# A new order of the vector and Pool work in a fused attention kernel, two constants as tensors, and the merge of the local heads one chunk earlier on TensorE

## The chip, the cores and the metric

One core of one Trainium2 chip. The metric is the device time of one execution in microseconds (us), as the median of several runs. Engines: PE is TensorE, DVE is VectorE, ACT is ScalarE, Pool is GpSimd, SP is SyncE, which here only issues DMAs.

## The reference, cut to what matters

Two blocks, each with a residual. First, causal attention with 16 heads of 8 over 16 sequences of 512 tokens; then two layers of a local transformer (8 heads of 64, windows of 64 with the window before) on the same tokens.

```python
x = x + attn(layernorm(x))                 # 16 heads, causal, rotary, softmax, @ wo.T
y = layernorm(x)
for l in range(2):
    h = shift_token(y)
    q, k, v = split(h @ wqkv[l])           # 8 heads of 64
    q = l2norm(q) * qs ; k = l2norm(k) * ks ; q, k = rotary_xpos(q, k)
    y = y + local_attention(q, k, v) @ wo[l]
    h = layernorm(shift_token(y)) * lg + lb
    a, g = split(h @ w1[l] + b1[l])
    y = y + (a * gelu(g)) @ w2[l] + b2[l]
x = x + y
```

`l2norm` divides by `max(norm, 1e-12)`, and the normalisations add 1e-5 to a variance: these are the two constants that the change turns into tensors.

## The kernel before

The kernel is written engine by engine, with semaphores by hand; the order in each engine's program is the order in the code. Each engine walks the same bodies `i` (one pair of sequences each) and in a body the same 16 *slots* `s`; a slot is one tile of 128 tokens of the local block (2 layers x 2 lanes x 4 tiles). There are 8 bodies with tiles, after two that only fill the pipeline. Three stages of different pairs run in one body: the local block of pair `i`, the causal attention of pair `i + 1`, and the projections of pair `i + 2`.

In each slot six *chunks* of the causal attention (`attention_step(s, 0)` to `(s, 5)`) are threaded between the steps of the local tile. A chunk is: scores on PE for the row maxima (`scores_max`, L587), the maxima on DVE (`row_maxima`, L977), scores on PE for the exponential (`scores_exp`, L600 and L602), the exponential on ACT (L1190). The maxima of all chunks use one PSUM bank and the exponentials another, so PE can write the next chunk only when DVE, or ACT, is done with the one before. Chunks 1 and 4 have two pieces each.

The steps of the local tile that matter here, with the engine and the line:

- `scores` on PE (L725, L734) give `maxima` on DVE (L1019 the maximum `nm`, L1022 the difference `PX`); odd slots then have `values` of the causal attention on PE (L645).
- `turn_o`, `project_qk` (L699) and `merge` (L786) on PE: the merge adds the heads of the tile before through `wo`; `add_heads` on DVE (L1048, `Z`) takes its result.
- `unit_heads(s+1)` on DVE (L1012, `QN`) multiplies the rotated q and k of the next tile (`RC`) by their inverse norms (`inv`). Both are single buffers, so that Pool may begin `over_norms(s+2)` (L1408, `inv`, a power) only after it. Behind it Pool does the cosine part (L1386, `RC`), the sine part in two halves (L1397, `RS`), their sum (L1403), then the root and the normalisation of the tile before (L1378, L1414, L1417).
- `norms(s+3)` on DVE: the sum of squares (L1029, `ss`) and its clamp (L1032). It waits for the `inv` that Pool makes in this slot, since `ss` is single too.
- `tokens`, `shifted_tokens`, `tile_moments` on DVE: statistics of the tile (L1053, L1058, L1063, L1064), and the variance plus 1e-5 (L1066, `veps`).
- `over_sums` on DVE (L1036, L1039, `ON`): the heads over their sums. PE's `scores` of the next slot wait for it (`on_ready`), since both use the same two banks.
- Even slots have the second half of a feed-forward piece: `ups` on PE, `gate_up` on DVE (L1076, `G`), `down` on PE (L828), `add_mlp` on DVE (L1084, and in the second layer the residual `XR`, L1089). Odd slots have its first half, `gates` and `last_chunk` (L810), whose gelus are on ACT, and `heads_over_sum` on DVE (L987, L990).
- The projections of the pair after next have steps in some slots, on DVE `next_cos` (L941), `next_sin` (L947 and the sum L949), `next_rest` (L953) and `next_low` (L957), on PE L567 and L572. `first_normalise` and `next_normalise` on Pool (L1342 with a power ahead) come twice each in a body.

## Time and profile before

| | |
|---|---|
| median of 3 runs | 2443.89 us (2443.87 to 2459.32) |
| the profiled execution | 2439.99 us, of which the span of the core is 2438.2 us |
| granted TensorE clock | 0.98 of full speed in the mean |
| PE busy | 2153.6 us (88% of the span) |
| Pool busy | 1773.9 us (73%) |
| DVE busy | 1763.4 us (72%) |
| ACT busy | 1553.0 us (64%) |

The span is what the profiler saw between the first and the last instruction; 1.8 us of the execution lie outside it. A busy time says how long an engine had an instruction, not that anything waited for it: where several engines are at 64 to 88% and hand work to each other, the waits and the order in time tell more. In the rows below `[0.52 <-DVE nmax L977]` reads: idle for 0.52 us ahead of this instruction, ended by DVE's instruction at line 977.

### The profile page before, as it was taken

The page shows a single profiled execution, that of the slowest core. Times are in us where ns is not written, and L with a number is a line of the kernel's source. Part 1 is how long each engine was busy: PE and PEld are TensorE (multiplying, and loading weights), DVE is VectorE, ACT ScalarE, POOL GpSimd, SP SyncE. Part 2 cuts the span into 40 slices and gives each one's busy share as a digit, 9 for nine tenths or more (in the row PEclk, how much of TensorE's full clock was granted, in tenths as well). Part 3 has the DMA queues.
Part 4 walks back from the last instruction along what each step waited for, and adds up shares of the span by engine and source line. Part 5 has one row for each costly group of instructions (what it writes and reads, how often), then busy time and mean ns, then how long its engine had stood idle before and what let it go on. Part 6 is the DMA issues. An engine that isn't in the chain of part 4 may idle for free.

```text
span 2438.2 us, 55022 instructions
## 1 busy us (share of the span) xinstructions
PE 2153.6 (88%) x20736; PEld 1447.8 (59%) x20736; DVE 1763.4 (72%) x4632; ACT 1553.0 (64%) x2510; POOL 1773.9 (73%) x1615
## 2 busy tenths in 40 slices
PE   4887899899999989998999999999899999988886
PEld 1444566665666666665666656666566666665654
DVE  4766777787777877788777777778777777666653
ACT  1445666676676667666766766766676667765553
POOL 2126768787777868787686777878787778788882
PEclk9999999999999999999999999999999999999997
DMA  4222121121212111121112112121121211111110
GB/s 138 65 66 54 40 53 49 44 59 45 57 37 60 52 46 49 48 59 46 49 49 59 44 45 58 33 64 51 39 51 47 60 48 36 25 32 27 28 25 23
DMA packets 115081, 119.56 MB, mean 49 GB/s; under 512 B 31945, under 2 KB 88054, under 8 KB 114818
## 3 DMA queue, kind: packets, MB, share of 16 engines
q1 hardware_dynamic: 114818, 116.04, 18.2%
q8 instruction: 167, 2.74, 0.5%
q14 instruction: 96, 0.79, 0.1%
HBM read 55.96 MB, written 20.97 MB: 32 GB/s over the span
## 4 chain that ended last, share of the span: by engine, by line
PE 38%; DVE 21%; ACT 14%; POOL 13%; issue 11%; DMA 1%; SPq 1%; ACTq 0%; DVEq 0%; POOLq 0%
PE ps L734 4%; PE ps L645 4%; POOL inv L1408 4%; DVE ps L977 4%; PE ps L554 4%; PE ps L828 3%; DVE nm L1019 3%; PE ps L587 3%; DVE ss L1029 3%; PE ps L712 3%; PE ps L600 2%; PE ps L567 2%; ACT PT L1190 2%; PE ps L810 2%; PE ps L819 2%
## 5 line engine op out<-in xcount | busy, mean ns | idle before, releaser
L977 DVE CUSTOM_DVE_ANT_0 ps<-ps,causal 128x512 f32<-128x512 f32 (+3 forms) x1024 | 492.4, 506 | 328.3 <-PE ps L587 322.3
L1408 POOL TENSOR_TENSOR inv<-ss,nhalf 128x16 f32<-128x16 f32 x128 | 377.7, 2950 | 394.0 <-DVE QN L1012 394.0
L1190 ACT ACTIVATE PT<-ps 128x512 f32<-128x512 f32 (+1 forms) x768 | 409.1, 536 | 352.5 <-PE ps L602 349.8
L587 PE MATMUL ps<-KA,QA 72*128 72x512 bf16 (+3 forms) x1024 | 275.1, 311 | 77.1 <-DVE nmax L977 72.9
L1397 POOL TENSOR_TENSOR RS<-RAW,rot 128x512 f32<-128x512 f32 x256 | 319.9, 1271 | 0.0
L1403 POOL TENSOR_TENSOR RC<-RC,RS 128x1024 f32<-128x1024 f32 x128 | 300.9, 2351 | 18.4
L600 PE MATMUL ps<-QA,KA 75*128 75x512 bf16 (+3 forms) x1024 | 286.8, 306 | 27.8 <-ACT PT L1190 26.0
L1386 POOL TENSOR_TENSOR RC<-RAW,rot 128x1024 f32<-128x1024 f32 x128 | 307.9, 2405 | 0.0
L1019 DVE TENSOR_REDUCE nm<-ps 128x8 f32<-128x1024 f32 x128 | 156.4, 1222 | 119.3 <-PE ps L734 119.3
L699 PE MATMUL ps<-wqkv,ZT 128*128 128x512 f32 x512 | 241.9, 595 | 0.0
L587 PEld LDWEIGHTS ps<-KA,QA 72*128 72x128 bf16 x1024 | 96.4, 100 | 235.3 <-DVE nmax L977 142.4
L1249 ACT COPY V_odd<-ps 128x512 f32<-128x512 f32 x128 | 75.0, 586 | 233.6 <-PE ps L712 232.1
L1029 DVE TENSOR_REDUCE ss<-SQ 128x16 f32<-128x1024 f32 x128 | 155.7, 1217 | 72.5 <-POOL inv L1408 65.5
L602 PE MATMUL ps<-causal_t,identb 128*128 128x128 bf16 x1024 | 200.9, 222 | 0.0
L1225 ACT ACTIVATE PX<-PX 128x1024 f32<-128x1024 f32 x128 | 136.5, 1067 | 54.8 <-DVE PX L1022 54.1
L600 PEld LDWEIGHTS ps<-QA,KA 75*128 75x128 bf16 x1024 | 101.0, 99 | 115.8 <-ACT PT L1190 64.7
L645 PE MATMUL ps<-PT,V 128*32 128x512 f32 (+3 forms) x2048 | 153.4, 440 | 9.1 <-DVE X L1003 2.9
L1022 DVE TENSOR_TENSOR PX<-ps,nm 128x1024 f32<-128x1024 f32 x128 | 156.7, 1224 | 4.4
L1012 DVE TENSOR_TENSOR QN<-RC,inv 128x1024 f32<-128x1024 f32 x128 | 156.5, 1223 | 0.0
L828 PE MATMUL ps<-w,G 128*128 128x128 f32 (+1 forms) x768 | 110.8, 297 | 44.8 <-DVE G L1076 44.8
L734 PEld LDWEIGHTS ps<-KT,QT 64*64 64x64 f32 x4096 | 114.3, 136 | 56.7 <-issue 56.7
L751 PE MATMUL ps<-V_even,PT 128*64 128x65 f32 x2048 | 147.2, 225 | 0.4
(122 smaller groups left out, 5304.9 us busy)
## 6 DMA issues: line engine op xcount, KB each, us to landing
V_even<-V_odd SPq DMA_DIRECT2D x256, 130.0 KB, 2.6
QA<-parts SPq DMA_DIRECT2D x192, 96.0 KB
KA<-parts SPq DMA_DIRECT2D x192, 96.0 KB
parts<-qkp SPq DMA_DIRECT2D x32, 384.0 KB, 3.5
X_next<-in_x SPq DMA_DIRECT2D x16, 256.0 KB, 3.1
X<-in_x SPq DMA_DIRECT2D x16, 256.0 KB, 2.9
x_kept<-X SPq DMA_DIRECT2D x16, 256.0 KB, 3.8
XR<-x_kept SPq DMA_DIRECT2D x32, 128.0 KB, 2.9
```

The lines of the kernel that those rows point to most:

```text
L587: last = pe.matmul(dst[:, c0:c0 + w], QA[e][0:QK_ROWS, h % UNIT, qt * P:(qt + 1) * P], KA[e][0:QK_ROWS, h % UNIT, 0:w], start=True, stop=True)
L600: pe.matmul(dst[:, c0:c0 + w], KA[e][0:ROWS, h % UNIT, kt * P:(kt + 1) * P], QA[e][0:ROWS, h % UNIT, kt * P:S], start=True, stop=False)
L645: last = pe.matmul(a_ps[32 * n:32 * (n + 1), kt * P:S], V1[z][:, kt, h * VW:h * VW + 32], PT1[:, n, c0:c0 + w], start=(kt == 0), stop=(kt ...
L699: mm = pe.matmul(ps[:, w, :], ZT[z][:, tt * P:(tt + 1) * P], wqkv[:, l, w * INNER:(w + 1) * INNER], start=True, stop=True)
L977: ins = v.tensor_tensor_reduce(for_max(i, x)[:, c0:c0 + w], for_max(i, x)[:, c0:c0 + w], causal[:, S - w:S], -1.0, -NEG, ALU.add, ALU.min, ...
L1019: v.tensor_reduce(nm[:, :], blocks, AX.X, ALU.max, negate=True).then_inc(max_ready.sem, 1)
L1029: v.tensor_reduce(ss[:, :], SQ.rearrange("p (h e) -> p h e", e=E2), AX.X, ALU.add).then_inc(ss_sum.sem, 1)
L1190: a.activation(PT1[:, h % UNIT, c0:c0 + w], for_exp(i, x)[:, 0:w], ACT.Exp, scale=SCALE1).then_inc(exped.sem, 1)
L1386: g.tensor_tensor(RC.rearrange(heads, w=2, h=H2), RAW[m % 2].rearrange(heads, w=2, h=H2), rot[:, l, tt, 0, :, :].unsqueeze(2).to_broadcast ...
L1397: ins = g.tensor_tensor(turned[:, w, :, :, :], by_half[:, w, :, :, :], table[:, w, :, :].unsqueeze(1).to_broadcast([P, H2, 2, E2 // 2]), A ...
L1403: g.tensor_tensor(RC, RC, RS, ALU.add).then_inc(added.sem, 1)
L1408: g.tensor_tensor(inv[:, :], ss[:, :], nhalf[:, :], ALU.pow).then_inc(inv_ready.sem, 1)
```

## The change

Five edits, in the order of the diff below:

1. Two new SBUF tensors, `tiny` (1e-24) and `eps` (1e-5), filled on Pool at the start. The clamp of the sums of squares (L1032) and the addition to the variances (L1066, L931) are `tensor_tensor` with these instead of `tensor_scalar` with a constant.
2. On PE `merge(s - 1)` stands ahead of chunk 1 instead of behind it.
3. On DVE `add_heads` stands ahead of chunk 1, `unit_heads` behind it, and `next_low` behind chunk 2. `norms` and `shifted_tokens` stand behind `gate_up` and `heads_over_sum`. `next_cos(1)` stands at the start of its slot, ahead of `maxima`.
4. The sum L949 is split off `next_sin` as `next_sum`; in slots 4 and 12 it stands at the slot's end.
5. On Pool `first_normalise(0)` stands at the end of slot 8 instead of slot 7, and SP's load of the next rows, which waits for it, in slot 10 instead of 8.

```diff
+        tiny = sb("tiny", [P, 2 * H2])
+        eps = sb("eps", [P, NT])
...
-        N_MADE = LANES + 9
+        N_MADE = 2 * LANES + 9
...
-                    if s == 8 and lives(i, 1):
+                    if s == 10 and lives(i, 1):
                         sp.wait_ge(*past(ln_out.sem[0], ln_out.at(later(i, 1), 1)))
                         load_first(1, 1)
...
                         project_qk(s + 3)
-                    attention_step(s, 1)
                     if tile_in(i, s - 1):
                         merge(s - 1)
+                    attention_step(s, 1)
                     attention_step(s, 2)
...
-                v.tensor_scalar(veps[:, :], mv[:, :, 1], EPS, None, ALU.add).then_inc(done.sem[z], 1)
+                v.tensor_tensor(veps[:, :], mv[:, :, 1], eps[:, :], ALU.add).then_inc(done.sem[z], 1)
...
                 v.tensor_tensor(rope_s[:, :], a_ps, sin1[:, :], ALU.mult).then_inc(roped.sem[z], 1)
+
+            def next_sum(n, z, w):
                 v.wait_ge(*past(roped.sem[z], roped.at(n, 2 * w + 2)))
                 v.tensor_tensor(rope_t[:, :], rope_t[:, :], rope_s[:, :], ALU.add).then_inc(rope_sum.sem[z], 1)
...
-                    v.tensor_scalar(ss[:, :], ss[:, :], 1e-24, None, ALU.max).then_inc(ss_ready.sem, 1)
+                    v.tensor_tensor(ss[:, :], ss[:, :], tiny[:, :], ALU.max).then_inc(ss_ready.sem, 1)
...
-                    v.tensor_scalar(veps[z][:, tt:tt + 1], mv[z][:, tt, 1:2], EPS, None,
+                    v.tensor_tensor(veps[z][:, tt:tt + 1], mv[z][:, tt, 1:2], eps[:, 0:1],
                                     ALU.add).then_inc(tile_var.sem, 1)
...
+                    if s % 8 == 4 and lives(i, 2):
+                        next_cos(two, z, 1)
                     if tile_in(i, s):
                         maxima(s)
                     attention_step(s, 0)
+                    if tile_in(i, s - 1):
+                        add_heads(s - 1)
+                    attention_step(s, 1)
                     if tile_in(i, s + 1):
                         unit_heads(s + 1)
+                    attention_step(s, 2)
                     if s % 8 == 4 and lives(i, 2):
-                        next_cos(two, z, 1)
                         next_low(two, z, 0)
                     if s % 8 == 6 and lives(i, 2):
                         next_low(two, z, 1)
-                    attention_step(s, 1)
-                    if tile_in(i, s - 1):
-                        add_heads(s - 1)
-                    attention_step(s, 2)
...
                     attention_step(s, 3)
-                    if tile_in(i, s + 3):
-                        norms(s + 3)
-                    if tile_in(i, s - 1):
-                        shifted_tokens(s - 1)
                     if b:
                         gate_up(p, 0)
                         gate_up(p, 1)
                     if s % 2 and unit_in(i, (s + 17) // 2):
                         heads_over_sum((s + 17) // 2)
+                    if tile_in(i, s + 3):
+                        norms(s + 3)
+                    if tile_in(i, s - 1):
+                        shifted_tokens(s - 1)
                     if tile_in(i, s - 1):
                         tile_moments(s - 1)
...
                         next_sin(two, z, 0)
+                        next_sum(two, z, 0)
+                    if s % 8 == 4 and lives(i, 2):
+                        next_sum(two, z, 1)
...
+            g.memset(tiny[:, :], 1e-24).then_inc(made, 1)
+            g.memset(eps[:, :], EPS).then_inc(made, 1)
...
-                    if s == 7 and lives(i, 1):
+                    if s == 8 and lives(i, 1):
                         first_normalise(later(i, 1), 0)
```

What this moves is shown at three places of slot 7 of a body in the middle, an odd slot without steps of the pair after next. First PE, from the q and k projection (`wqkv`, `ZT`) on; `wo`, `OT` is the merge, `KA`, `QA` a piece of the scores for the maxima, `QA`, `KA` one for the exponentials. Before:

```order
L699 MATMUL ps<-wqkv,ZT 128x512 x2
L587 MATMUL ps<-KA,QA 128x384
L587 MATMUL ps<-KA,QA 128x128
L600 MATMUL ps<-QA,KA 128x384
L602 MATMUL ps<-causal_t,identb 128x128
L600 MATMUL ps<-QA,KA 128x128
L602 MATMUL ps<-causal_t,identb 128x128
L786 MATMUL ps<-wo,OT 128x128 x4
L587 MATMUL ps<-KA,QA 128x256
L600 MATMUL ps<-QA,KA 128x256
L602 MATMUL ps<-causal_t,identb 128x128
```

The same place of the changed kernel (its line numbers are higher by 2):

```order
L701 MATMUL ps<-wqkv,ZT 128x512 x2
L788 MATMUL ps<-wo,OT 128x128 x4
L589 MATMUL ps<-KA,QA 128x384
L589 MATMUL ps<-KA,QA 128x128
L602 MATMUL ps<-QA,KA 128x384
L604 MATMUL ps<-causal_t,identb 128x128
L602 MATMUL ps<-QA,KA 128x128
L604 MATMUL ps<-causal_t,identb 128x128
L589 MATMUL ps<-KA,QA 128x256
L602 MATMUL ps<-QA,KA 128x256
L604 MATMUL ps<-causal_t,identb 128x128
```

The merge has moved from between chunks 1 and 2 to ahead of both, and chunk 2 now follows chunk 1 at once.

Second DVE, from chunk 0 to chunk 2 (`ps,nmax` is a piece of a chunk, `QN` the unit heads, `Z` the added heads). Before:

```order
L977 ISA ps,nmax<-ps,causal 128x512
L977 ISA nmax 128x1
L1012 TENSOR_TENSOR QN<-RC,inv 128x1024
L977 ISA ps,nmax<-ps,causal 128x384
L977 ISA nmax 128x1
L977 ISA ps,nmax<-ps,causal 128x128
L977 ISA nmax 128x1
L1048 TENSOR_TENSOR Z<-ps,Z_first 128x128
L977 ISA ps,nmax<-ps,causal 128x256
```

And of the changed kernel:

```order
L981 ISA ps,nmax<-ps,causal 128x512
L981 ISA nmax 128x1
L1052 TENSOR_TENSOR Z<-ps,Z_first 128x128
L981 ISA ps,nmax<-ps,causal 128x384
L981 ISA nmax 128x1
L981 ISA ps,nmax<-ps,causal 128x128
L981 ISA nmax 128x1
L1016 TENSOR_TENSOR QN<-RC,inv 128x1024
L981 ISA ps,nmax<-ps,causal 128x256
```

The unit heads and the added heads have changed places around chunk 1.

Third DVE between chunks 3 and 4 of the same slot (`ss` the sums of squares and their clamp, `stats`, `mv`, `veps` the tile's moments, `rec`, `MG` the heads of the causal attention over their sums). Before:

```order
L1029 TENSOR_REDUCE ss<-SQ 128x16
L1032 TENSOR_SCALAR ss<-ss 128x16
L1058 BN_STATS stats<-XN 128x6
L987 RECIPROCAL rec<-ps 128x16
L990 TENSOR_TENSOR MG<-ps,rec 128x4x32
L1063 COPY spare<-nhalf 128x1
L1064 BN_AGGR mv<-stats 128x2
L1066 TENSOR_SCALAR veps<-mv 128x1
L977 ISA ps,nmax<-ps,causal 128x384
```

And of the changed kernel:

```order
L991 RECIPROCAL rec<-ps 128x16
L994 TENSOR_TENSOR MG<-ps,rec 128x4x32
L1033 TENSOR_REDUCE ss<-SQ 128x16
L1036 TENSOR_TENSOR ss<-ss,tiny 128x16
L1062 BN_STATS stats<-XN 128x6
L1067 COPY spare<-nhalf 128x1
L1068 BN_AGGR mv<-stats 128x2
L1070 TENSOR_TENSOR veps<-mv,eps 128x1
L981 ISA ps,nmax<-ps,causal 128x384
```

The sums of squares stand behind the heads over their sums, and both constants have become second inputs from SBUF.

## Rows read from the trace of the kernel before

**Rows 1.** Waits by engine and line: us in total, times, longest.

```profile
POOL inv L1408 <- DVE QN L1012: 394.0, 92, 8.6
...
PE ps L587 <- DVE nmax L977: 72.9, 116, 3.9
```

**Rows 2.** Line L1019, one per slot, in three stretches: durations, first and last start.

```profile
L1019 DVE TENSOR_REDUCE nm<-ps x17: 1211/1224/1225, 789.7 to 1072.8; 128x8 f32<-128x1024 f32 x17
...
L1019 DVE TENSOR_REDUCE nm<-ps x11: 1214/1224/1225, 1929.2 to 2094.0; 128x8 f32<-128x1024 f32 x11
...
L1019 DVE TENSOR_REDUCE nm<-ps x7: 1218/1224/1225, 2094.0 to 2185.5; 128x8 f32<-128x1024 f32 x7
```

**Rows 3.** Timeline of PE in slots 2 and 3: start us, us, engine, line.

```profile
822.89 1.10 PE L734 MATMUL ps<-KT,QT 64*64 64x128 f32 x32
...
824.87 1.88 PE L699 MATMUL ps<-wqkv,ZT 128*128 128x512 f32 x4
827.27 0.39 PE L587 MATMUL ps<-KA,QA 72*128 72x384 bf16 x2 [0.52 <-DVE nmax L977]
...
827.84 1.11 PE L786 MATMUL ps<-wo,OT 128*128 128x128 f32 x8
...
838.58 0.59 PE L725 MATMUL ps<-band,identb 128*128 128x512 bf16 x2
839.10 1.10 PE L734 MATMUL ps<-KT,QT 64*64 64x128 f32 x32
...
843.37 1.88 PE L699 MATMUL ps<-wqkv,ZT 128*128 128x512 f32 x4
```

**Rows 4.** Timeline of DVE in slot 2.

```profile
827.07 1.22 DVE L1012 TENSOR_TENSOR QN<-RC,inv 128x1024 f32<-128x1024 f32 x1
828.20 0.56 DVE L977 CUSTOM_DVE_ANT_0 ps<-ps,causal 128x384 f32<-128x384 f32 x1
...
832.20 1.22 DVE L1029 TENSOR_REDUCE ss<-SQ 128x16 f32<-128x1024 f32 x1
833.45 0.27 DVE L1032 TENSOR_SCALAR ss<-ss 128x16 f32<-128x16 f32 x1
...
834.84 0.16 DVE L1066 TENSOR_SCALAR veps<-mv 128x1 f32<-128x1 f32 x1
834.90 0.68 DVE L941 TENSOR_TENSOR rope_t<-ps,cos 128x512 f32<-128x512 f32 x1
...
836.23 0.20 DVE L1036 RECIPROCAL rec<-ps 128x8 f32<-128x8 f32 x1
836.46 0.69 DVE L1039 TENSOR_TENSOR ON<-ps,rec 128x512 f32<-128x512 f32 x1
```

**Rows 5.** Timeline of Pool in slot 2.

```profile
828.43 2.92 POOL L1408 TENSOR_TENSOR inv<-ss,nhalf 128x16 f32<-128x16 f32 x1 [3.32 <-DVE QN L1012]
831.32 2.36 POOL L1386 TENSOR_TENSOR RC<-RAW,rot 128x1024 f32<-128x1024 f32 x1
833.64 2.50 POOL L1397 TENSOR_TENSOR RS<-RAW,rot 128x512 f32<-128x512 f32 x2
```

**Rows 6.** Timeline in slots 4 and 5: DVE with two SBUF inputs beside Pool.

```profile
870.96 2.35 POOL L1403 TENSOR_TENSOR RC<-RC,RS 128x1024 f32<-128x1024 f32 x1
...
871.53 2.33 DVE L949 TENSOR_TENSOR rope_t<-rope_t,rope_s 128x512 f32<-128x512 f32 x1
...
882.63 2.92 POOL L1408 TENSOR_TENSOR inv<-ss,nhalf 128x16 f32<-128x16 f32 x1 [6.96 <-DVE QN L1012]
...
885.21 0.69 DVE L953 TENSOR_TENSOR rope_s<-rope_t,qkp 128x512 f32<-128x512 f32 x1
```

**Rows 7.** Lines L949, L1032: durations in ns, min/median/max, first and last start.

```profile
L949 DVE TENSOR_TENSOR rope_t<-rope_t,rope_s x32: 691/693/2332, 23.5 to 1870.2; 128x512 f32<-128x512 f32 x32
...
L1032 DVE TENSOR_SCALAR ss<-ss x128: 175/878/3462, 192.8 to 2364.7; 128x16 f32<-128x16 f32 x128
```

**Rows 8.** Groups by line: busy us, mean ns of one, idle before.

```profile
L1342 POOL TENSOR_SCALAR XN_next<-X_next,mv_next,rstd_next 128x128 f32<-128x128 f32 x64 | 61.8, 978 | 0.0
```

## The prediction, as it was made before the run

> **What bounds the kernel now.** I read the waits first, then the start of each slot, then one even and one odd slot on PE, DVE and Pool side by side. The waits show a loop and no single full engine. Pool's longest wait is for DVE's unit heads before it may start the next inverse norms, 394.0 us in 92 waits, and PE waits 72.9 us for maxima ahead of the next chunk [rows 1]. Idle time of Pool costs nothing in itself; it says that Pool follows DVE. The starts of L1019 give the length of a slot: 16 slots of a body in the middle take 283.1 us (1072.8 - 789.7), the first ten slots of the seventh body, which has no projections of a later pair, take 164.8 us, and the next six, where the chunks run out, 91.5 us [rows 2]. In slot 2 PE's scores end at 823.99 (822.89 + 1.10); the projection L699 starts at 824.87, and chunk 1 starts at 827.27 after PE has stood 0.52 us for the maxima of chunk 0; the merge follows it at 827.84 [rows 3]. In slot 3 the scores end at 840.20, and `values` pushes L699 to 843.37 [rows 3], so there chunk 1 has no such wait. DVE does the unit heads at 827.07, ahead of chunk 1 at 828.20 [rows 4], and Pool's power starts 0.14 us after they end [rows 5].
>
> **PE: the merge ahead of chunk 1.** I count from the end of the scores. L699 keeps PE some 1.8 us, the merge 0.95 (1.11 with the tail that overlaps the next work) [rows 3]. In an even slot chunk 1 starts at 0.88 + 1.8 + 0.95 = 3.6 us (before: 3.3, with the stall of 0.52, which goes). In an odd slot it starts at 3.17 + 1.8 + 0.95 = 5.9, and I take 5.8, as L699's last part also overlaps. What is late next is chunk 2: nothing stands between the two any more, and it needs the maxima of chunk 1, which come 0.39 after the start of the matmuls (one matmul's length, [rows 3]) and 0.87 for two pieces on DVE (828.20 to the end of the second) [rows 4], so about 1.4 us after chunk 1. The merge used to fill that time. So the stall is moved, not removed: none gained in even slots, about 0.4 lost in odd ones.
>
> **DVE and Pool: the chain behind chunk 1.** With T the start of chunk 1 on PE: its maxima end at T+1.3; the unit heads, now behind them, take 1.22 and end at T+2.5 [rows 4]; Pool's power starts 0.15 later and takes 2.92, to T+5.55 [rows 5]. DVE's chunks 2 and 3, `gate_up` and the heads over their sums lie beside that. `norms` needs this power (single `ss`), so the sum of squares, 1.22 [rows 4], runs from T+5.6 to T+6.8, while Pool has begun L1386, which lasts 2.36 to T+7.9, and then the two halves of L1397, 1.25 each [rows 5].
>
> Now the two constants. Before, the clamp takes 175 ns at best, 878 ns in the median, 3462 at most [rows 7]: it waits for Pool. The addition L1066 took 0.16 [rows 4]. After the edit both have two inputs in SBUF, and DVE instructions of that form do wait: L949 started at 871.53 inside L1403 (870.96 to 873.31) and took 2.33 instead of 0.69, ending one L949 after Pool's instruction, less 0.14 [rows 6, 7]. Under Pool's power L953, of the same form, took its plain 0.69 [rows 6]. No row shows such an instruction under L1386 or L1397, so the wait there is bounded by nothing (as under L1408) and by the rest of Pool's instruction (as under L1403). I take the latter: L1386 and L1397, like L1403, stream two long inputs. The clamp then ends when L1386 does, T+7.9, and not at 6.95. Statistics and copies take 0.65, and `veps` meets the first half of L1397 and ends with it, at T+9.1.
>
> The Trainium skill's page "SBUF — State Buffer", section "Who interferes with whom", says that a DVE instruction with two SBUF inputs contends with any GpSimd instruction that reads SBUF. The rows agree for L1403 and not for the power, which reads SBUF too; by the page alone the sum would be the same, since what stands beside the clamp is L1386.
>
> Behind `veps`: chunk 4 with two pieces 0.87, T+9.95; L1036 and L1039 0.9 (836.23 to 837.15) [rows 4], T+10.8. That frees the banks, and PE's next scores take 1.6 (838.58 to 840.20) [rows 3]: T+12.4. So an even slot takes 3.6 + 12.4 = 16.0, an odd one 5.8 + 12.4 = 18.2, a pair 34.2, eight pairs 273.6.
>
> **Extras of a body.** Slots 4, 6, 8 and 10 turn the half piece behind `add_mlp` ahead of the next scores: I estimate 0.95 each, 3.8. In slots 2, 4, 10 and 12 a projection step of 0.68 [rows 4] stands ahead of chunk 4: 2.8. In slots 3, 5, 11 and 13 a projection on PE stands behind chunk 5, of which 0.6 shows: 2.4. Smaller turns and a late DVE behind slot 14: 1.5. In slot 9 Pool has `first_normalise`, now at the end of slot 8, and `next_normalise` in a row; each is four times 0.978 [rows 8] and a power and copy of 1.2, together 10.2 us, of which some 1.9 are more than its slack. Sum 12.4. A body: 273.6 + 12.4 = 286.0 against 283.1, +2.9.
>
> It holds gains that pay for most of the loss: L949 no longer stands 1.64 us in the middle of slots 4 and 12 [rows 6, 7], the 3.4 us clamps of some slots become one end of L1386, `next_cos` hides under PE's scores, and `down` finds its input ready. Memsets and SP's later load I cost at nothing: the load has four slots to its reader; were the cover gone it would cost a load of some us per body.
>
> **Sum.** Six bodies with all stages, +2.9 each: +17. Seventh body, ten slots: 5 x 34.2 + 0.95 x 3 = 173.9 against 164.8 [rows 2]: +9. Its other six slots and the last body have no maxima; there the unit heads wait for the merge, about 1 us later per slot, part of it hidden: I take +8 for the six, of bounds 0 and 15, and +5 for the last body, of bounds -5 and 18. Together +39 on the profiled 2440.0: 2479. The median lies 3.9 above that execution: 2483, I say 2482. A difference under 1% (24 us) is about what a measurement of this kernel cannot tell from none.
>
> **Rivals.** *The small instructions do not wait* (the other side). A tensor_tensor of 16 or 1 elements may slip in where a long one does not. Then `veps` is done at T+7.7, the banks are free at T+9.4, 1.4 earlier in even slots; in odd ones PE's own work ends at about T+10.1 and 0.7 is gained. 8 x 2.1 = 17 a body at most; as the extras on PE stay, I take 11, thus 286 - 11 - 283 = -8 a body, -50 in six, and the last two bodies come out even: 2390. It decides if L1036 and L1070 of the new kernel show some 0.2 us. For it speaks L953 [rows 6], against it L949 [rows 7]. The Trainium skill's page "VectorE: DVE Perf Modes", section "Mode 2×_2P — use both read ports for one tensor", gives that mode to instructions with one tensor alone; by this rule the clamp would lose the reason for its wait, and the time would be this one. The row on L949 speaks against it.
>
> *Only the clamp waits.* One element per lane is read at once; `veps` then ends at T+8.7, about 0.45 earlier: 16 x 0.45 = 7 a body, -43 in six: 2440, no change that can be told.
>
> *The clamp loses the port again and again.* The longest clamps before, 3.46 us [rows 7], stood over two ends of Pool's instructions. If that becomes the rule, 1.25 more in half the slots of seven bodies: +70, 2552.
>
> **Chances.** Forecast 0.55, small ones free 0.20, clamp alone 0.18, port lost 0.07. My estimates of overlap leave the forecast some 30 us each way, 2450 to 2515, so that a third of it lies within 1%. The range goes from 2388, the first rival, to 2528. Faster: 0.19 and a little of the third, 0.22; slower: 0.36 of the forecast, the last rival and a rest, 0.45; same 0.33.
>
> **What would show it.** Right: Pool's power starts 2 us later in even and 4 in odd slots behind the start of the slot; L1036 ends with Pool's L1396 and L1070 with its L1407, around 1 us each; PE shows a wait for maxima at chunk 2 and none at chunk 1; body length near 286. Wrong: L1036 and L1070 near 0.2 us; slots shorter than 16 us in even places; or ACT, not DVE, ending the wait for the scores.

## The result, and the profile after

The changed kernel takes 2466.36 us in the median of 13 runs (2461.05 to 2477.95), the kernel before 2450.59 us in 13 runs beside them (2440.86 to 2460.13). The ratio is 1.0071, with a 95% interval of 1.0049 to 1.0094: slower, by less than 1%. 2482.0 us were forecast, in a range of 2388 to 2528. The profiled execution took 2462.75 us, with a span of 2461.0 us against 2438.2 before.

The busy times of the changed kernel: DVE has 81 us more than before, PE 6 more, Pool 32 less.

```profile
PE 2159.6 (88%) x20736; PEld 1449.2 (59%) x20736; DVE 1844.7 (75%) x4632; ACT 1557.6 (63%) x2510; POOL 1742.0 (71%) x1617
```

The maxima of the tiles, one per slot, over the whole execution and in the three stretches of [rows 2]: nanoseconds of one (least, median, most), first and last start.

```profile
L1023 DVE TENSOR_REDUCE nm<-ps x128: 1208/1224/1227, 214.5 to 2422.6; 128x8 f32<-128x1024 f32 x128
...
L1023 DVE TENSOR_REDUCE nm<-ps x17: 1212/1224/1227, 788.2 to 1074.9; 128x8 f32<-128x1024 f32 x17
...
L1023 DVE TENSOR_REDUCE nm<-ps x11: 1214/1224/1225, 1934.6 to 2109.2; 128x8 f32<-128x1024 f32 x11
...
L1023 DVE TENSOR_REDUCE nm<-ps x7: 1210/1225/1226, 2109.2 to 2208.6; 128x8 f32<-128x1024 f32 x7
```

The same line over the whole execution of the kernel before:

```profile
L1019 DVE TENSOR_REDUCE nm<-ps x128: 1209/1224/1226, 224.2 to 2397.0; 128x8 f32<-128x1024 f32 x128
```

With [rows 2] this splits the 22.8 us between the two spans. The first tile starts 9.7 us earlier (214.5 against 224.2). Six full bodies take 1720.1 us (1934.6 - 214.5) against 1705.0: +15.1. The seventh body's first ten slots take 174.6 against 164.8: +9.8. Its last six take 99.4 against 91.5: +7.9. From there to the end of the span it is 252.4 (2461.0 - 2208.6) against 252.7: -0.3.

Slot 2 of a middle body, PE of the changed kernel. The scores end at 822.21, the merge stands ahead of chunk 1, chunk 1 starts 3.5 us behind the scores without a wait, and chunk 2 waits 0.45 us for the maxima. Before, the wait of 0.52 us stood at chunk 1 [rows 3].

```profile
821.11 1.10 PE L736 MATMUL ps<-KT,QT 64*64 64x128 f32 x32
...
824.81 1.05 PE L788 MATMUL ps<-wo,OT 128*128 128x128 f32 x8
825.71 0.38 PE L589 MATMUL ps<-KA,QA 72*128 72x384 bf16 x2
...
827.10 0.28 PE L589 MATMUL ps<-KA,QA 72*128 72x256 bf16 x1 [0.45 <-DVE nmax L981]
```

The same slot on Pool and then on DVE, to be laid beside [rows 4, 5]:

```profile
828.27 2.92 POOL L1418 TENSOR_TENSOR inv<-ss,nhalf 128x16 f32<-128x16 f32 x1 [2.71 <-DVE QN L1016]
831.16 2.37 POOL L1396 TENSOR_TENSOR RC<-RAW,rot 128x1024 f32<-128x1024 f32 x1
833.48 2.50 POOL L1407 TENSOR_TENSOR RS<-RAW,rot 128x512 f32<-128x512 f32 x2
```

```profile
826.90 1.22 DVE L1016 TENSOR_TENSOR QN<-RC,inv 128x1024 f32<-128x1024 f32 x1
...
830.27 0.87 DVE L1080 SCALAR_TENSOR_TENSOR G<-ps,b,G 128x256 f32<-128x256 f32 x2
831.29 1.22 DVE L1033 TENSOR_REDUCE ss<-SQ 128x16 f32<-128x1024 f32 x1 [0.15 <-POOL inv L1418]
832.54 1.01 DVE L1036 TENSOR_TENSOR ss<-ss,tiny 128x16 f32<-128x16 f32 x1
...
834.03 0.74 DVE L1070 TENSOR_TENSOR veps<-mv,eps 128x1 f32<-128x1 f32 x1
...
836.25 0.69 DVE L1043 TENSOR_TENSOR ON<-ps,rec 128x512 f32<-128x512 f32 x1
836.86 0.41 DVE L1088 TENSOR_TENSOR Z<-ps,Z 128x256 f32<-128x256 f32 x1
837.37 1.39 DVE L1093 TENSOR_TENSOR XR<-XR,Z 128x256 f32<-128x256 f32 x1
```

The clamp L1036 ends at 833.55, Pool's L1396 at 833.53. The addition L1070 ends at 834.77, the first half of Pool's L1407 at 834.73 (833.48 + 1.25). Over the whole execution 125 of 128 clamps end within 0.12 us of an end of L1396, and 123 of 128 additions within 0.12 us of an end of L1407. The durations by line:

```profile
L1036 DVE TENSOR_TENSOR ss<-ss,tiny x128: 174/1012/3446, 183.9 to 2393.4; 128x16 f32<-128x16 f32 x128
...
L1070 DVE TENSOR_TENSOR veps<-mv,eps x128: 158/732/1990, 243.2 to 2441.9; 128x1 f32<-128x1 f32 x128
```

The waits (us in total, times, longest). Against [rows 1] Pool waits more for the unit heads, PE more for maxima. New at the top is DVE's wait for the merge: `add_heads` now stands ahead of chunk 1, as the merge does. `down` on PE (L830) has hardly a wait for `gate_up` left.

```profile
POOL inv L1418 <- DVE QN L1016: 471.8, 118, 7.7
...
DVE Z L1052 <- PE ps L788: 166.4, 124, 3.4
...
PE ps L589 <- DVE nmax L981: 88.6, 146, 2.3
...
PE ps L830 <- DVE G L1080: 1.9, 2, 1.0
```

### The profile page after: what moved, and what is told of

It reads as the page before. It is cut to its first block, busy times and chain, and to the rows that moved or that the text cites. A ratio compares the mean times of both kernels' runs of the same rounds, so it can differ in the third digit from the quotient of the medians.

```text
span 2461.0 us, 55024 instructions
## 1 busy us (share of the span) xinstructions
PE 2159.6 (88%) x20736; PEld 1449.2 (59%) x20736; DVE 1844.7 (75%) x4632; ACT 1557.6 (63%) x2510; POOL 1742.0 (71%) x1617
## 3 DMA queue, kind: packets, MB, share of 16 engines
q1 hardware_dynamic: 114818, 116.04, 17.3%
## 4 chain that ended last, share of the span: by engine, by line
PE 42%; DVE 24%; POOL 16%; issue 8%; ACT 8%; DMA 1%; SPq 1%; DVEq 0%; POOLq 0%; ACTq 0%
POOL inv L1418 11%; PE ps L701 8%; PE ps L736 5%; PE ps L647 5%; PE ps L788 4%; DVE ss L1033 4%; PE ps L556 4%; DVE ps L981 4%; DVE QN L1016 4%; DVE ss L1036 3%; PE ps L589 3%; PE ps L727 3%; PE ps L602 2%; DVE ON L1043 2%; PE ps L812 1%
## 5 line engine op out<-in xcount | busy, mean ns | idle before, releaser
L1407 POOL TENSOR_TENSOR RS<-RAW,rot 128x512 f32<-128x512 f32 x256 | 319.3, 1270 | 0.0
L1413 POOL TENSOR_TENSOR RC<-RC,RS 128x1024 f32<-128x1024 f32 x128 | 302.3, 2362 | 18.6 <-POOL RS L1407 0.4
L1396 POOL TENSOR_TENSOR RC<-RAW,rot 128x1024 f32<-128x1024 f32 x128 | 303.1, 2368 | 0.0
L1023 DVE TENSOR_REDUCE nm<-ps 128x8 f32<-128x1024 f32 x128 | 156.4, 1222 | 111.7 <-PE ps L736 111.7
L788 PEld LDWEIGHTS ps<-wo,OT 128*128 128x128 f32 x1024 | 134.1, 191 | 63.0 <-issue 59.1
L736 PE MATMUL ps<-KT,QT 64*64 64x128 f32 x4096 | 151.0, 288 | 0.0
```

The lines of the kernel that those rows point to most:

```text
L736: mm = pe.matmul(ps[b * WIN:(b + 1) * WIN, 2 + s, j * P:(j + 1) * P], QT[half, j, b * WIN:(b + 1) * WIN], keys, start=False, stop=j == PAI ...
L1396: g.tensor_tensor(RC.rearrange(heads, w=2, h=H2), RAW[m % 2].rearrange(heads, w=2, h=H2), rot[:, l, tt, 0, :, :].unsqueeze(2).to_broadcast ...
L1407: ins = g.tensor_tensor(turned[:, w, :, :, :], by_half[:, w, :, :, :], table[:, w, :, :].unsqueeze(1).to_broadcast([P, H2, 2, E2 // 2]), A ...
L1413: g.tensor_tensor(RC, RC, RS, ALU.add).then_inc(added.sem, 1)
```

## The experiments

Twelve kernels were run, each against the kernel before on the same chip (its medians were 2437.6 to 2449.0 us). Ratios are to that kernel, with their 95% intervals.

| kernel | median us | ratio | interval |
|---|---|---|---|
| before, constants as tensors (edit 1 alone) | 2492.4 | 1.0190 | 1.0158 to 1.0222 |
| before, merge part alone (edit 2 and its share of edit 3) | 2539.7 | 1.0369 | 1.0343 to 1.0395 |
| before, steps of the later pair alone (edit 4 and their share of edit 3) | 2371.9 | 0.9730 | 0.9710 to 0.9751 |
| before, edit 5 alone | 2452.4 | 1.0059 | 1.0043 to 1.0075 |
| changed | 2466.4 | 1.0071 | 1.0049 to 1.0094 |
| changed, constants as scalars | 2431.2 | 0.9918 | 0.9892 to 0.9943 |
| changed, merge part undone | 2450.8 | 1.0012 | 0.9986 to 1.0038 |
| changed, both undone: the order alone | 2349.7 | 0.9647 | 0.9626 to 0.9669 |
| changed, scalars, unit heads first | 2397.1 | 0.9792 | 0.9764 to 0.9819 |
| changed, both constants on Pool | 2398.2 | 0.9843 | 0.9822 to 0.9864 |
| changed, two buffers for `ss` and `inv` | 2546.5 | 1.0452 | 1.0424 to 1.0479 |
| the order alone, constants on Pool | 2369.2 | 0.9674 | 0.9646 to 0.9702 |
| the order alone, constants on Pool, two buffers | 2341.8 | 0.9565 | 0.9538 to 0.9592 |

**The constants, put into the kernel before and taken out of the changed one.**

```diff
-                v.tensor_scalar(veps[:, :], mv[:, :, 1], EPS, None, ALU.add).then_inc(done.sem[z], 1)
+                v.tensor_tensor(veps[:, :], mv[:, :, 1], eps[:, :], ALU.add).then_inc(done.sem[z], 1)
...
-                    v.tensor_scalar(ss[:, :], ss[:, :], 1e-24, None, ALU.max).then_inc(ss_ready.sem, 1)
+                    v.tensor_tensor(ss[:, :], ss[:, :], tiny[:, :], ALU.max).then_inc(ss_ready.sem, 1)
...
-                    v.tensor_scalar(veps[z][:, tt:tt + 1], mv[z][:, tt, 1:2], EPS, None,
+                    v.tensor_tensor(veps[z][:, tt:tt + 1], mv[z][:, tt, 1:2], eps[:, 0:1],
```

> The kernel before with edit 1 alone. P: the addition to the variance grows from 0.154 us to some 0.7 us where it meets Pool's stream, the clamp stays near 0.9 us; up to 0.57 us a slot, 16 x 0.4 = 6 us a body, about +45 us: 2495 us, ratio 1.018 (1.010 to 1.025). R: the constants cost nothing, 2450 us, ratio 1.000 (0.997 to 1.003).

> The changed kernel with edit 1 undone: clamp and additions are tensor_scalar with a constant again, all else as changed. Theory P (the small tensor_tensor instructions wait for Pool's port, and these waits make the loss): the addition to the variance (was 0.725 us in the mean, 0.154 before the change) shrinks to about 0.16 us, the clamp stays near 0.9 us as it waited before too; 0.57 us come off DVE's chain ahead of chunk 4 in each slot, some 16 x 0.5 = 8 us a body, 50 us in all: about 2415 us, ratio to before 0.985 (0.98 to 0.99). Rival R (the new order makes the loss, by unit heads and inverse norms that come later): no change against the changed kernel, about 2466 us, ratio 1.007 (1.003 to 1.011).

Alone they cost 1.9%, as theory P says. In the changed kernel they cost 1.5 points (1.0071 to 0.9918); P had said 2.2, and the ratio lies just outside its range. R falls in both. By line, first in the changed kernel with scalars, then in the kernel before with tensors:

```profile
L1036 DVE TENSOR_SCALAR ss<-ss x128: 174/1008/3439, 185.6 to 2352.1; 128x16 f32<-128x16 f32 x128
...
L1070 DVE TENSOR_SCALAR veps<-mv x128: 153/154/155, 245.4 to 2400.9; 128x1 f32<-128x1 f32 x128
```

```profile
L1068 DVE TENSOR_TENSOR veps<-mv,eps x128: 159/389/1643, 251.7 to 2460.8; 128x1 f32<-128x1 f32 x128
```

The clamp waits for Pool in either form (1008 ns as a scalar, 1012 as a tensor). The addition of one element per lane never waits as a scalar. As a tensor it waits in 124 of 128 slots of the changed kernel, and in 86 of 128 of the kernel before with tensors. In the changed kernel the price of edit 1 is that of the addition, since the clamps are alike there. In the kernel before the clamp changes too: in slot 9 (mean of the second to sixth body) it grows from 1.0 to 3.1 us, and slots 1 and 9 take 5.0 of the 7.7 us by which a body grows.

P has the wait right, but not what it is worth. Between the profiles of the changed kernel with tensors and with scalars lie 41.0 us. By the starts of L1023, 16.9 of them are in the six full bodies (2.8 a body, where P had 8), 14.0 in the seventh and 12.6 in the last, and the fill loses 2.5. Counted from the end of PE's scores, slots 2, 4, 6, 7, 10 and 12 get shorter by 0.3 to 0.6 us with scalars; slots 3, 5, 11 and 13 do not. There PE's own work closes the slot. It holds a wait of 0.56 us for ACT's gelus, and PE comes to the next scores (L727) 0.74 us after DVE has freed their banks with L1043; slot 3 of the changed kernel:

```profile
854.91 1.09 PE L812 MATMUL ps<-XT_half,w 128*85 128x256 f32 x4 [0.56 <-ACT G L1270]
...
857.04 0.59 PE L727 MATMUL ps<-band,identb 128*128 128x512 bf16 x2
```

```profile
855.61 0.69 DVE L1043 TENSOR_TENSOR ON<-ps,rec 128x512 f32<-128x512 f32 x1
```

And slot 9 grows from 19.4 to 22.5 us with scalars, as Pool's power starts 1.7 us later behind chunk 1 there.

**The merge part, put into the kernel before, taken out of the changed one, and split.** On PE the merge stands ahead of chunk 1 or behind it, on DVE:

```diff
                     attention_step(s, 0)
-                    if tile_in(i, s + 1):
-                        unit_heads(s + 1)
+                    if tile_in(i, s - 1):
+                        add_heads(s - 1)
                     attention_step(s, 1)
-                    if tile_in(i, s - 1):
-                        add_heads(s - 1)
+                    if tile_in(i, s + 1):
+                        unit_heads(s + 1)
```

> The kernel before with the merge ahead of chunk 1 on PE, the heads' addition ahead of chunk 1 and the unit heads behind it on DVE, and nothing else. R: this is the loss: the norms stand ahead of gate_up here, so that DVE also waits for the later inverse norms with gate_up behind them; +2.9 us a body or more: 2475 us, ratio 1.010 (1.005 to 1.020). P: nothing, as the stall on PE only moves from chunk 1 to chunk 2 and the slot is closed by the waits for the port: 2450 us, ratio 1.000 (0.996 to 1.004).

> The changed kernel with the merge behind chunk 1 on PE, the unit heads ahead of chunk 1 and the heads' addition behind it on DVE, as before; the constants and the rest of the order as changed. R: the inverse norms start 2 us (even slots) and 4 us (odd) earlier again, and the loss of 15 us in six bodies and of 17 us in the seventh goes, while the shorter fill stays: about 2435 us, ratio 0.993 (0.985 to 0.998). P: the place of the unit heads is not what costs, since the norms meet Pool's stream either way: about 2466 us, ratio 1.006 (1.002 to 1.010).

Alone it costs 3.7%, far more than R had (2.0% at most). The waits of the kernel before with this part alone:

```profile
POOL inv L1408 <- DVE QN L1012: 528.2, 118, 9.5
...
DVE ss L1029 <- POOL inv L1408: 186.4, 119, 5.1
...
PE ps L828 <- DVE G L1076: 109.5, 63, 3.8
```

DVE's norms wait 186.4 us for the later power. `gate_up` stands behind them there, so PE's `down` waits 109.5 us in 63 slots; in the kernel before those two waits are 65.5 and 44.8 us. With edit 3's `gate_up` ahead of the norms they are 57.0 and 1.9 us in the changed kernel. Taking the merge part out of the changed kernel gains only 0.6% (1.0012, between the ranges of R and P). That is not its price there, as the next lines show.

With the merge part taken out something else goes wrong: the addition, still a `tensor_tensor` here, now meets Pool's long sum L1413 in 51 of 128 slots and ends with it. Its mean is 1.23 us then, not 0.72. One such slot of that kernel, DVE and then Pool:

```profile
820.92 1.99 DVE L1070 TENSOR_TENSOR veps<-mv,eps 128x1 f32<-128x1 f32 x1
```

```profile
820.56 2.34 POOL L1413 TENSOR_TENSOR RC<-RC,RS 128x1024 f32<-128x1024 f32 x1
```

So the two losses hide each other, and the next run takes both away.

**The order alone** (edit 3 without the merge part, and edits 4 and 5; both diffs above are taken back).

> Edits 3 (without the heads' addition and the unit heads), 4 and 5 alone: constants as scalars and the merge part as before, on top of the changed order of the rest. If the parts add up, the constants cost 35 us (run of the changed kernel with scalars: 2431 against 2466) and the merge part 16 us (2451 against 2466) in this order, and this kernel stands at 2466 - 35 - 16 = 2415 us, ratio 0.987 (0.982 to 0.991). Rival: the two losses are one and the same (with the merge back, the additions to the variance took 1.2 us instead of 0.7, so taking both away gains less or more than the sum): then 2431 us, 0.992 to 0.995, if the merge part costs nothing once the constants are scalars, or below 2405 us, if the longer waits with the merge back are what hid its gain.

It measured 0.9647, 3.5% faster than before and below what the sum of the parts gave: the case that the longer additions had hidden the gain of the merge part's going. The change therefore holds a gain of 3.5% and a loss of 4.2 points of ratio (0.9647 to 1.0071). On top of this order the constants alone cost 3.7 points (to 1.0012) and the merge part alone 2.7 (to 0.9918); together they cost less than their sum. In the old order the merge part cost 3.7 points; so the new one, with `gate_up` ahead of the norms, spares it about one.

To split the merge part, the unit heads were set back ahead of both, with the merge and the heads' addition still ahead of chunk 1 (scalars):

```diff
                     attention_step(s, 0)
+                    if tile_in(i, s + 1):
+                        unit_heads(s + 1)
                     if tile_in(i, s - 1):
                         add_heads(s - 1)
                     attention_step(s, 1)
-                    if tile_in(i, s + 1):
-                        unit_heads(s + 1)
```

> The changed kernel with scalars as constants, with the merge ahead of chunk 1 on PE and the heads' addition ahead of chunk 1 on DVE as changed, but the unit heads ahead of both, where they stood before. It tells apart what of the merge part costs (2431 us with it, 2350 without, constants as scalars in both). Theory U (the late unit heads, and the inverse norms and norms behind them): the power starts at 4.4 us of an even slot again and not at 6.0, and the time is that without the merge part, ratio 0.966 (0.960 to 0.972). Rival M (the merge on PE ahead of chunk 1 costs by itself, since PE stands ahead of chunk 2 and DVE waits for the merge with chunk 1 behind it): ratio 0.985 (0.978 to 0.992), though the power starts early.

0.9792 lies in M's range, at its lower end, and above U's, and the power does start at 4.4 us of an even slot. So both cost: 1.26 points are the late unit heads, 1.45 come with the early merge. PE's wait for maxima, in this kernel and in the order alone:

```profile
PE ps L589 <- DVE nmax L981: 135.7, 164, 3.8
```

```profile
PE ps L589 <- DVE nmax L981: 46.6, 81, 3.5
```

Slots 1 and 9 alone are longer by 1.6 and 3.8 us, of 7.9 us per body (means of the second to sixth). There the clamp waits over two ends of Pool's instructions: it takes 2.8 and 3.4 us, and 0.7 and 1.0 in the order alone. In slot 9 PE then stands 3.8 us for the maxima, and its granted clock falls to 1.2 GHz, the lower of its two levels, for part of the slot: 0.90 of full speed in the mean of slot 9, 0.98 in the order alone. So a part of what such a clamp costs is the clock. Such a clamp in slot 1 of the kernel before, DVE and then Pool:

```profile
816.22 3.46 DVE L1032 TENSOR_SCALAR ss<-ss 128x16 f32<-128x16 f32 x1
```

```profile
814.83 2.37 POOL L1386 TENSOR_TENSOR RC<-RAW,rot 128x1024 f32<-128x1024 f32 x1
817.15 2.50 POOL L1397 TENSOR_TENSOR RS<-RAW,rot 128x512 f32<-128x512 f32 x2
```

It passes over the end of L1386 (817.20) and that of the first half of L1397, and ends with the second at 819.68. In the second to sixth body such clamps over 2 us occur 6 times before and with edit 5 alone, 11 times with tensors alone and with the merge part undone, 10 times with the unit heads first, 3 times with the steps of the later pair alone, once in the changed kernel with scalars, and never in the changed kernel or in the order alone. Why one clamp waits over two ends and another, which starts equally long after L1386, does not (1.39 us here, 1.38 in the changed kernel, where the clamp took 1.01) no run shows.

**What in the order gains.** First the steps of the later pair alone (`next_cos(1)` ahead of `maxima`, `next_low` behind chunk 2, the sum split off as in edit 4):

> The kernel before with the steps of the later pair alone moved on DVE: next_cos(1) at the start of its slot, next_low behind chunk 2, the sum split off and at the slot's end in slots 4 and 12. Theory F1 (these steps make the shorter fill): the first maxima of a tile come 9 us earlier than in the kernel before (224 us of the span), and slots 4 and 12 lose about 1.6 us each, 3 us a body: 2450 - 9 - 20 = 2421 us, ratio 0.988 (0.983 to 0.993). Rival F2 (first_normalise in slot 8, or norms behind gate_up, shortens the fill): the first tile starts at 224 us as before, and only the slots 4 and 12 gain: 2430 us, ratio 0.992 (0.988 to 0.997).

0.9730, more than either theory. Slots 4 and 12 lose 3.8 and 2.8 us: the sum no longer waits in L1403, and `next_cos` stands under PE's scores. Slots 1, 6 and 14 lose 2.1, 1.5 and 0.9 more, where the clamps come out shorter (slot 1: 1.0 us in place of 3.46). The first tile starts at 221.1, so of F1's 9 us 3.1 are there.

In the six full bodies these steps are all that the order gains: they take 1643.4 us here, 1645.4 in the order alone, 1705.0 before. By the profiles the order alone is still 22.8 us shorter, and 18.1 of that lie in the last body. PE's granted clock is 0.96 of full speed there, 0.92 with these steps alone and 0.91 before, so that a part of it may be the clock. The one part of the order that was not run by itself is the move of `norms` and `shifted_tokens` behind `gate_up` and `heads_over_sum`; what it is worth is not shown.

Then edit 5 alone:

```diff
-                    if s == 8 and lives(i, 1):
+                    if s == 10 and lives(i, 1):
                         sp.wait_ge(*past(ln_out.sem[0], ln_out.at(later(i, 1), 1)))
                         load_first(1, 1)
...
-                    if s == 7 and lives(i, 1):
+                    if s == 8 and lives(i, 1):
                         first_normalise(later(i, 1), 0)
```

> The kernel before with edit 5 alone: Pool's first_normalise at the end of slot 8, SP's load of the next rows in slot 10. Theory F5 (this edit makes most of the shorter fill): in the fill Pool no longer stands 6.6 us for the variance and 5.3 us for the rows' store ahead of the parts of the maxima that PE waits for, and the first tile starts 6 us earlier, at 218 us of the span instead of 224.2; in the bodies the two normalisations of slot 9 stand in a row and cost up to 2 us there, which slots 7 and 8 give back in part. Together 0 to -8 us, ratio 0.998 (0.993 to 1.003). Rival: the fill is shorter through the constants or the unit heads (the changed kernel has 214.5 us, the one with the constants and the merge part undone 219.5), and the first tile starts at 224 us as before; the bodies lose up to 2 us each: ratio 1.004 (1.000 to 1.008).

F5 falls: the ratio of 1.0059 lies in the rival's range, and the first tile starts at 225.2. Pool in the fill, before and with edit 5:

```profile
137.26 1.03 POOL L1354 TENSOR_TENSOR first_rstd<-first_veps,nhalf 128x4 f32<-128x4 f32 x1 [6.60 <-DVE first_veps L931]
143.61 0.19 POOL L1340 TENSOR_TENSOR pool_spare<-nhalf 128x1 f32<-128x1 f32 x1 [5.31 <-DMA x_kept<-X]
...
146.87 0.21 POOL L1367 TENSOR_TENSOR nparts<-nmax,unit 128x16 bf16<-128x16 f32 x1
```

```profile
142.76 0.22 POOL L1367 TENSOR_TENSOR nparts<-nmax,unit 128x16 bf16<-128x16 f32 x1 [12.47 <-DVE nmax L977]
...
143.83 1.03 POOL L1354 TENSOR_TENSOR first_rstd<-first_veps,nhalf 128x4 f32<-128x4 f32 x1
```

The wait for the rows' store is gone, and the maxima that follow come 6.2 us earlier; but 4.5 of this are given back within 16 of the row maxima, behind the two normalisations in a row. In the bodies slot 9 grows by 6.9 us on average (24.2 against 17.3), where the clamp is 3.4 us in four bodies of five and the granted clock is 0.87.

**The port taken out of the way.** Pool does the clamp while it waits for the unit heads, and the addition ahead of its root; DVE's clamp and addition go, and ACT's next squares wait for the sum and no longer for the clamp:

```diff
-                    v.tensor_tensor(ss[:, :], ss[:, :], tiny[:, :], ALU.max).then_inc(ss_ready.sem, 1)
...
+                    g.tensor_scalar(ss[:, :], ss[:, :], 1e-24, None, ALU.max).then_inc(ss_ready.sem, 1)
...
+                    g.tensor_scalar(veps[z][:, tt:tt + 1], mv[z][:, tt, 1:2], EPS, None,
+                                    ALU.add).then_inc(tile_var.sem, 1)
```

> The changed kernel with clamp and addition to the variance of the tiles done by Pool itself (tensor_scalar just ahead of its powers; the clamp while Pool waits for the unit heads), and not on DVE. Theory P: both waits for the port, 1.02 and 0.72 us a slot, leave DVE's chain, and Pool pays 0.3 us in its shadow; more than with scalars on DVE, which took back only the 0.57 us of the additions: 16 x 1.2 = 19 us a body at most, I take half: about 2400 us, ratio 0.980 (0.970 to 0.988). Rival: the slot is by then closed by PE's own work or by the later inverse norms, and it ends where the kernel with scalars did, 2431 us, 0.992 (0.988 to 0.995).

> The new order without the merge part, and clamp and addition to the variance on Pool, ahead of its powers. Theory P: the scalar clamp still waits for Pool there, 0.83 us in the mean where its plain time is 0.17; without it and the addition of 0.15 DVE's chain is some 0.8 us shorter in each slot, of which PE's work behind it hides a half: 16 x 0.4 = 6 us a body, 2350 - 45 = 2305 us, ratio 0.946 (0.938 to 0.958). Rival: PE's own work and the chunks close the slot by now, and Pool's two extra instructions (some 0.3 us each) are nothing or a loss: 0.965 (0.960 to 0.972).

In the changed kernel this gains 2.3 points, as P says. In the order alone it gains nothing (0.9674 against 0.9647), as the rival says: part of what DVE saves it waits for later: its norms wait 97.0 us for the power (54.1 in the order alone), and the residual `XR`, which also has two SBUF inputs, takes 49.6 us in all (32.4). With Pool's constants, then in the order alone:

```profile
L1088 DVE TENSOR_TENSOR XR<-XR,Z x32: 426/1678/2503, 433.2 to 2364.7; 128x256 f32<-128x256 f32 x32
```

```profile
L1093 DVE TENSOR_TENSOR XR<-XR,Z x32: 425/805/2094, 438.1 to 2344.4; 128x256 f32<-128x256 f32 x32
```

Last, two buffers, so that Pool's power runs ahead of the unit heads:

```diff
-        ss = sb("ss", [P, 2 * H2])
-        inv = sb("inv", [P, 2 * H2])
+        ss = [sb(f"ss{n}", [P, 2 * H2]) for n in range(2)]
+        inv = [sb(f"inv{n}", [P, 2 * H2]) for n in range(2)]
...
-                    v.wait_ge(*past(inv_ready.sem, inv_ready.at(i, m)))
+                    v.wait_ge(*past(inv_ready.sem, inv_ready.at(i, m - 1)))
...
-                    g.wait_ge(*past(qn_ready.sem, qn_ready.at(i, m)))
+                    g.wait_ge(*past(qn_ready.sem, qn_ready.at(i, m - 1)))
```

> The changed kernel with two buffers each for the sums of squares and the inverse norms, so that Pool's power may run ahead of the unit heads and DVE's norms don't wait for it; constants as tensors. Theory W (the merge part costs because unit heads, power and norms follow one another behind chunk 1): Pool's power starts up to 3 us before the unit heads end, norms start with no wait, at about T + 5 instead of T + 5.6 or later, and meet Pool's cosine part one step on: the loss of the merge part (16 us) goes and more, about 2430 us, ratio 0.992 (0.975 to 1.000). Rival D (DVE's own length and the wait of PE for the maxima of chunk 1 close the slot): 2466 us as the changed kernel, 1.004 to 1.010.

> The same with two buffers each for the sums of squares and the inverse norms. In the kernel with two buffers alone the power ran ahead, but Pool's streams came 3 us earlier and met the addition to the variance and the steps of the later pair on DVE (2.0 and 2.8 us each), and it lost 3.8 per cent against the changed kernel. Theory P: the addition is on Pool now, so most of that loss goes; the waits of the norms for the inverse (54 us in 27 waits without the merge part) go too; four steps of the later pair a body still wait 2.1 us each: ratio 0.950 (0.940 to 0.965). Rival: an early power does harm by itself, since it stands in Pool's queue ahead of the roots of the tiles or takes Pool's slack: 0.975 to 1.010.

In the changed kernel both theories fall: 1.0452, the slowest of all. Pool's power does run ahead, but that moves Pool's long sum under the addition, and the cosine part under the steps of the later pair. DVE and then Pool of that kernel in two slots:

```profile
867.14 2.00 DVE L1070 TENSOR_TENSOR veps<-mv,eps 128x1 f32<-128x1 f32 x1
...
881.75 2.81 DVE L957 TENSOR_TENSOR rope_s<-rope_t,qkp 128x512 f32<-128x512 f32 x1
```

```profile
866.78 2.35 POOL L1413 TENSOR_TENSOR RC<-RC,RS 128x1024 f32<-128x1024 f32 x1
...
881.64 2.38 POOL L1396 TENSOR_TENSOR RC<-RAW,rot 128x1024 f32<-128x1024 f32 x1 [7.57 <-DVE QN L1016]
```

The addition's median is 1843 ns there, and 81 of 128 end with L1413. With the constants on Pool and the merge part undone the same buffers gain 1.1 points, as P says there: 0.9565, the fastest kernel of this study, 4.4% below the kernel before.

## Why the prediction was right

The forecast was a sum of small terms, and these can be laid beside the trace one by one.

- **The chain behind chunk 1.** With T = 825.71: power at T+2.56 (foreseen T+2.65), norms done at T+6.80 (T+6.8), clamp at T+7.84 with L1396 (T+7.9), addition at T+9.06 with the first half of L1407 (T+9.1). The stall on PE went from chunk 1 to chunk 2, as it said.
- **The pairs of slots.** From the prediction's 34.2 us and its extras, pairs of slots 0/1 to 14/15 should take 34.2, 35.5, 36.4, 35.2, 37.1, 36.4, 35.5, 35.7. From the starts of L1023, in the mean of the second to sixth body, they took 34.1, 36.5, 36.1, 34.9, 37.7, 36.1, 35.4, 35.9. A body: 286.0 foreseen, 286.7 measured.
- **The single slots**, counted as the prediction counted them, from the end of PE's scores: chunk 1 starts 3.49 us behind it in even slots (foreseen 3.6) and 5.78 in six of the eight odd ones (5.8), and the plain slots 0, 1 and 7 take 15.9, 18.2 and 18.2 us (16.0, 18.2 and 18.2). By L1023 slots 0 and 1 look exchanged, 18.2 and 15.9: that is DVE, which is 2.4 us behind PE's scores at slot 1. `XR` takes 2.0 us there (0.42 where it does not wait), then come chunk 5 and the statistics of the later pair, and PE does slot 1's `values` meanwhile.
- **Two slots were mis-sized** by more than 1 us, and hide among small gains elsewhere. Slot 3 takes 20.0 us (18.8): `values` waits 1.1 us there. The profile names no releaser, but by the program it waits for the later pair's `next_sin` (L949), whose end at 839.71 is 0.10 us earlier. That one stands on DVE behind `XR`, which takes 1.39 us in the rows of slot 2 above (0.42 where it does not wait); the prediction gave that wait no price. Slot 8 takes 18.3 us (17.0): PE stands 1.91 us for the half piece, and from 944.2 to 947.6 its granted clock is 0.50 of full speed (1.2 GHz), so that the scores take 1.78 us and not 1.10. Slot 3's `values`, then slot 8:

```profile
839.81 2.36 PE L647 MATMUL ps<-PT,V 128*32 128x512 f32 x32 [1.10 <-issue]
```

```profile
944.16 0.69 PE L556 MATMUL ps<-ident,Z 128*128 128x128 f32 x2 [1.91 <-DVE Z L1088]
...
946.17 1.78 PE L736 MATMUL ps<-KT,QT 64*64 64x128 f32 x32
```

- **The signs.** L1036 ends with L1396 and L1070 with L1407, and PE's wait is at chunk 2 in every slot, as said. Pool's power starts 1.3 us later in even and 3.2 later in odd slots behind the scores (6.1 against 4.7, and 8.9 against 5.7), less than the 2 and 4 foreseen. ACT, a sign of being wrong, does hold up PE ahead of the scores in slots 3, 5, 11 and 13, by 0.56 us; it did so before the change too, and the prediction's 0.6 for PE's projection covers it in the sum (0.7 measured).
- **Sum.** Six bodies +15.1 (foreseen +17), the seventh +9.8 and +7.9 (+9 and +8), last body and end -0.3 (+5), fill -9.7 (none). The mis-sized term is the fill, which the prediction left out altogether, and with it the last body: 15 of the 16 us between the foreseen +39 and the 22.8 of the profiles. Edit 5 shows 6.2 us of the fill's gain and gives 4.5 back when it stands alone; how the parts come to 9.7 together stays open (the first tile starts at 210 to 225 us in the kernels here). Between the medians the loss is 15.8 us, where 38 were forecast (2482 against the 2443.89 known then); the range of 140 us would have held no change at all. So that the time met the range says little; what speaks for the prediction is its terms.
- **Rivals.** *Small instructions do not wait* falls by L1070's 732 ns. *Only the clamp waits* falls with it. *The clamp loses the port again and again* did not become the rule in the changed kernel, but slot 1, slot 9 or both pay it in nearly every middle body of five kernels (before, tensors alone, merge part undone, unit heads first, edit 5 alone).
- The Trainium skill's page "VectorE: DVE Perf Modes", section "Mode 2×_2P — use both read ports for one tensor", would explain why the scalar clamp waits at all: it lets one tensor take both ports. The runs agree on the 16 elements (1008 ns) and show no wait for the one element (154 ns). The rival that the tensor form would lose the wait is refuted: 1012 ns.

What the prediction did not see is what its net of +2.9 us a body was made of. It named the gains ("`next_cos` hides under PE's scores", L949's wait) as paying for most of the loss and gave them no price of their own. Measured apart, the order's gains are 3.5%, and the loss is 4.2 points. A net that comes out right says little about its parts.

## What to carry to other kernels

Two edits on engines that share a port or a buffer do not add up: measure each alone, on the old order and on the new, before a bundle that comes out even is dropped; here a 3.5% gain lay under it. A tiny instruction on the critical chain is priced by what can stand beside it on the engine it shares a port with, at least to the end of one such instruction, so that a change of order, or a buffer that lets that engine run ahead, changes its price. And price a wait by what closes each slot: 0.57 us off the chain of every slot was worth 2.8 us in a body of 16, not 8. Where such an instruction can go to the other engine's idle time, move it, and then look where the saved time is waited for next.

## What the runs showed of the hardware

- A tensor_tensor of one element per lane with two SBUF inputs waits for the end of Pool's streaming tensor_tensor as one of 512 does: 0.73 us in the median of the changed kernel, up to 1.99, beside 0.154 for its scalar form.
- A scalar clamp of 16 elements per lane waits just as its tensor form does (1008 and 1012 ns). Some of them pass over two ends of Pool's instructions and take 2.5 to 3.5 us; most orders have these in the same slots of nearly every middle body or not at all, but with the steps of the later pair alone slot 9 has one in two bodies of five.
- Pool does the same clamp and addition in 258 and 238 ns (medians in the order alone).
- PE's granted clock fell to half, 1.2 GHz, within middle bodies while or right after PE stood 1.9 us (slot 8 of the changed kernel) or 3.8 us (slot 9 with the unit heads first) for DVE.
